# A recommendation tower on one core: a third operand in PSUM, a load on another queue, two more zero matmuls, and a top layer moved in the last tile

## The chip, the core and the metric

The kernel runs on one core of a Trainium2 chip. The core has five engines that run their own instruction streams and meet at semaphores: TensorE (PE; its weight loads are listed as PEld), VectorE (DVE), ScalarE (ACT), GpSimd (POOL) and SyncE (SP, which here only issues transfers). SBUF and PSUM are the on-chip memories, each with 128 partitions; PSUM, 8 banks of 512 float32 per partition, is where matmuls write. The metric is device microseconds (us) from one execution of the whole program; lower is better. The kernel before took 460.1 us (median of 3 runs, 460.09 to 461.55).

## The reference

2048 rows. For each row, 26 table rows of 32 numbers are gathered (`e`, 2048 x 26 x 32), two layers of products over pairs of fields are formed and summed over the 32 numbers, and a three-layer perceptron follows:

```python
e = jnp.stack([tbl_0[ids[:, 0]], ..., tbl_25[ids[:, 25]]], axis=1)
x1 = einsum('bik,bjk,hij->bhk', e, e, W1) + b1[None, :, None]
x2 = einsum('bik,bjk,hij->bhk', x1, e, W2) + b2[None, :, None]
z = sum(concatenate([x1, x2], axis=1), axis=-1)
h = concatenate([z, dense_ctx], axis=1)
h = maximum(h @ W_top1 + b_top1, 0)      # 272 -> 512
h = maximum(h @ W_top2 + b_top2, 0)      # 512 -> 256
y = h @ W_top3                           # 256 -> 1
```

Everything is float32; `H` is 128 for both pair layers.

## The kernel before, in words

**Tiles.** The 2048 rows are 16 tiles of 128 rows; two tiles (an even and an odd one, `u` = 0 and 1) are a block, and the top layers run once for a block (256 columns, `BOTH`), except in the last block, where they run once for each tile (`COLS[0]`, `COLS[1]`). Because the pair layers are summed over the 32 numbers, they are folded into sums over 32 x 32 products of fields, which matmuls form ("folded sums").

**A tile's path.** (1) POOL gathers 20 of the 26 fields, one indirect DMA for each (`gather`, L563), in three groups named by `ARRIVAL`: fields X to Y (8), Y to F (8), and C to X (4 of its 10; the other 6 fields of that third group are small tables, which DVE and PE look up with one-hot matrices, L1061 and L677). POOL waits only until the buffer `E[u]` of two tiles before has been transposed, so it runs ahead freely. (2) DVE transposes each group (`group_turned`, L1103) and multiplies fields with fields (`group_products`: L1114 one large product, L1122 the runs of small ones). For the first two groups it first copies the transposed fields into PSUM bank 7 (`fields`, L1110), and the products read one operand from SBUF and one from that copy; for the third group both operands are read from SBUF. (3) ACT spreads the transposed fields into a block-diagonal operand (`fill_blockdiag`, L930), group by group. (4) PE forms the sums of products: four octets a tile, each `rows0_sums` (L649, needs ACT's fill) and `rows1_sums` (L663, needs DVE's products); ACT copies them out (L898 to L915), and SP moves a few of them within SBUF (L519, L523). (5) PE runs the next tile's lookups (L677) and `z_sums`, 31 matmuls over all folded sums (L705); ACT copies z (L938). (6) Top layers: `top1` (L723 to L725, ACT L944), `top2` (L733, ACT L950), then DVE weights the result (L1138, L1141) and `top3` (L741) sums it; the last block uses `top3_direct` (L749) instead.

**The order of the work** is written out by hand, for each engine: `even_tile` puts `top1` of the block before between the octets, `odd_tile` puts `top2` there, and `last_tile` has its own order, on PE and on ACT. DVE's order in a tile is: the three groups in turn, then the one-hot matrices for the next lookup.

**The start.** ACT's queue issues three loads of its own: the row numbers of tile 0, a bias, and the row numbers of tiles 1 to 15 (`idx_all`, L844). SP's queue issues W1, then W2 in four parts (`W2_PARTS`, L475, which `V1` of L597 and L598 needs in that order), then constants, row numbers for the lookups, six small tables, and the dense inputs. PE runs 8 matmuls on zeros (L581) before the weights are there; their result is not used. Then PE, ACT and DVE combine W1 and W2 (L594 to L638) while tile 0's fields are gathered.

## Time and profile before

| what | value |
|---|---|
| median of 3 runs | 460.1 us |
| the profiled execution, its own time | 460.0 us |
| its span, first to last instruction | 458.2 us |
| PE busy | 447.9 us, 98% |
| PEld busy | 428.6 us, 94% |
| DVE busy | 338.4 us, 74% |
| ACT busy | 331.8 us, 72% |
| POOL busy | 315.0 us, 69% |
| POOL, idle between two gathers | 97.8 us in 321 places |
| chain that ended last | PE 62%, POOL 26%, issue 9% |
| mean granted TensorE clock | 0.996 |

How to read it: all engines are laid over each other, so a busy share says how full an engine is and not what sets the end. The chain that ended last is followed back from the last instruction, at each step to what released it. PE's busy time is that of pipelined matmuls with modelled ends. The gathers' idle time of 0.30 us each is not a wait for another engine: POOL needs it between two of them.

### The profile page before, as it was taken

How to read it: one execution, taken by the hardware profiler on the slowest of the kernel's cores; microseconds unless marked ns; L12 is line 12 of the kernel's file. 1: busy time of each engine (PE TensorE's matmuls, PEld its weight loads, DVE VectorE, ACT ScalarE, POOL GpSimd, SP SyncE). 2: the span in 40 equal slices, each digit the busy share in tenths (PEclk: the TensorE clock that was granted, in tenths of full speed). 3: DMA queues.
4: the chain of work that ended last, by engine and by line, in shares of the span. 5: the costliest groups of instructions: out<-in, count | busy, mean ns of one | idle time of the engine just before them, and what ended most of it. 6: DMA issues, size and time to landing. Idle time of an engine off the chain costs nothing.

```text
span 458.2 us, 11826 instructions
## 1 busy us (share of the span) xinstructions
PE 447.9 (98%) x4530; PEld 428.6 (94%) x4530; DVE 338.4 (74%) x614; ACT 331.8 (72%) x923; POOL 315.0 (69%) x326
## 2 busy tenths in 40 slices
PE   7999998989999999999999999999999999999997
PEld 7969998989999989999999999999999999999996
DVE  7599999695959498795959596977959595957000
ACT  4578978679686766878686777778676867677652
POOL 5787777777777777777777777777777777773000
PEclk8999999999999999999999999999999999999999
DMA  9635121211212121202111120212120121110000
GB/s 209 159 83 119 15 56 15 57 14 22 49 20 52 15 54 14 58 12 53 16 20 48 16 52 13 55 13 54 13 53 14 19 49 16 19 14 16 1 9 0
DMA packets 27247, 18.15 MB, mean 40 GB/s; under 512 B 11449, under 2 KB 24784, under 8 KB 27216
## 3 DMA queue, kind: packets, MB, share of 16 engines
q1 hardware_dynamic: 14688, 12.23, 9.8%
q0 software_dynamic: 10304, 5.30, 8.8%
q10 hardware_dynamic: 2224, 0.21, 0.4%
q8 instruction: 19, 0.31, 0.3%
q14 instruction: 12, 0.10, 0.1%
HBM read 15.90 MB, written 0.01 MB: 35 GB/s over the span
## 4 chain that ended last, share of the span: by engine, by line
PE 62%; POOL 26%; issue 9%; DVE 1%; DMA 1%; ACT 1%; ACTq 0%; DVEq 0%; POOLq 0%
POOL embedding_sb L563 26%; PE bank L663 18%; PE bank L705 17%; PE bank L649 11%; PE bank L733 5%; PE bank L677 5%; PE bank L723 2%; PE bank L724 2%; DMA idx_all_sb<-ids 1%; PE bank L741 1%; PE bank L725 1%; DMA embedding_sb<-tbl,idx_all_sb 1%; DVE shared_sb L1114 0%; DVE shared_sb L1122 0%; DVE shared_sb L1103 0%
## 5 line engine op out<-in xcount | busy, mean ns | idle before, releaser
L563 POOL DMA_INDIRECT embedding_sb<-tbl,idx_all_sb x322 | 314.8, 978 | 101.5 <-issue 97.8
L1061 DVE TENSOR_TENSOR one_hot_sb<-lookup_ids_sb,bank 125x2048 bf16<-125x2048 int32 (+1 forms) x30 | 115.2, 3882 | 0.0
L705 PE MATMUL bank<-sums_sb,shared_sb 128*128 128x128 f32 x992 | 114.6, 276 | 0.0
L705 PEld LDWEIGHTS bank<-sums_sb,shared_sb 128*128 128x128 f32 x992 | 112.0, 192 | 2.6 <-issue 2.6
L915 ACT ACTIVATE sums_sb<-bank 128x432 f32<-128x432 f32 x128 | 68.0, 531 | 38.6 <-PE bank L663 37.4
L907 ACT ACTIVATE sums_sb<-bank 32x96 f32<-32x96 f32 (+1 forms) x256 | 64.8, 253 | 3.0
L663 PE MATMUL bank<-blockdiag_sb,products_sb 128*128 128x108 f32 x512 | 64.5, 279 | 0.0
L663 PE MATMUL bank<-blockdiag_sb,shared_sb 128*128 128x108 f32 x512 | 64.5, 279 | 0.0
L663 PEld LDWEIGHTS bank<-blockdiag_sb,shared_sb 128*128 128x128 f32 x512 | 59.7, 192 | 0.0
L663 PEld LDWEIGHTS bank<-blockdiag_sb,products_sb 128*128 128x128 f32 x512 | 59.7, 192 | 0.0
L930 ACT ACTIVATE blockdiag_sb<-shared_sb 32x256 f32<-32x256 f32 (+1 forms) x96 | 43.6, 455 | 12.8 <-DVE shared_sb L1103 11.7
L930 ACT ACTIVATE blockdiag_sb<-products_sb 32x256 f32<-32x256 f32 (+1 forms) x96 | 43.6, 454 | 12.0 <-DVE products_sb L1103 10.9
L1103 DVE STREAM_TRANSPOSE shared_sb<-embedding_sb 128x256 f32<-128x256 f32 (+1 forms) x24 | 17.0, 708 | 39.4 <-DMA embedding_sb<-tbl,idx_all_sb 31.6
L649 PEld LDWEIGHTS bank<-blockdiag_sb,shared_sb 128*80 128x80 f32 x512 | 40.7, 152 | 4.3 <-issue 1.8
L649 PE MATMUL bank<-blockdiag_sb,shared_sb 128*80 128x44 f32 x512 | 41.1, 243 | 2.3 <-ACT blockdiag_sb L930 2.3
L649 PEld LDWEIGHTS bank<-blockdiag_sb,products_sb 128*80 128x80 f32 x512 | 40.2, 152 | 2.8 <-ACT blockdiag_sb L930 0.9
L649 PE MATMUL bank<-blockdiag_sb,products_sb 128*80 128x44 f32 x512 | 41.0, 243 | 0.7 <-ACT blockdiag_sb L930 0.7
L898 ACT ACTIVATE gram_sb<-bank 16x320 f32<-16x320 f32 x64 | 27.4, 428 | 18.9 <-PE bank L649 18.3
L1103 DVE STREAM_TRANSPOSE products_sb<-embedding_sb 128x256 f32<-128x256 f32 (+1 forms) x24 | 17.0, 709 | 31.5 <-DMA embedding_sb<-tbl,idx_all_sb 30.5
L677 PE MATMUL bank<-table_parts_sb,one_hot_sb 125*128 125x96 bf16 x840 | 38.2, 206 | 0.0
L677 PEld LDWEIGHTS bank<-table_parts_sb,one_hot_sb 125*128 125x128 bf16 x840 | 37.6, 98 | 0.0
L733 PE MATMUL bank<-top_activations_sb,w_top_sb 128*128 128x256 f32 (+1 forms) x144 | 30.6, 358 | 0.5 <-ACT top_activations_sb L944 0.5
(117 smaller groups left out, 508.3 us busy)
## 6 DMA issues: line engine op xcount, KB each, us to landing
lookup_ids_sb<-ids_lookup SPq DMA_DIRECT2D x15, 384.0 KB, 3.6
embedding_sb<-tbl,idx_all_sb POOLq DMA_INDIRECT x322, 2.4
w_top_sb<-w_top_in SPq DMA_DIRECT2D x2, 512.0 KB
sums_sb<-gram_sb SPq DMA_DIRECT2D x64, 16.0 KB
sums_sb<-w2t SPq DMA_DIRECT2D x1, 640.0 KB, 9.5
blockdiag_sb<-tbl SPq DMA_DIRECT2D x4, 156.2 KB
sums_sb<-w2t SPq DMA_DIRECT2D x1, 512.0 KB, 7.9
sums_sb<-gram_sb SPq DMA_DIRECT2D x32, 8.0 KB
```

The lines of the kernel that those rows point to most:

```text
L563: pool.indirect_dma_start(out=E[u][:, f * K:(f + 1) * K], out_offset=None, in_=tables[f], in_offset=bass.IndirectOffsetOnAxis(ap=idx_all[: ...
L649: mm = pe.matmul(bank[0:R0, T_BANK[r], b * Q4 * N0:(b + 1) * Q4 * N0], Q[u][:, 8 * o + b, 0:R0], BD[u][:, 8 * o + b, :, 0:N0], start=True, ...
L663: mm = pe.matmul(bank[0:R1, HALF_BANK[k], b * Q4 * N1:(b + 1) * Q4 * N1], Q[u][:, 8 * o + 4 * k + b, LO1:HI1], BD[u][:, 8 * o + 4 * k + b, ...
L677: mm = pe.matmul(looked_up[f], one_hot[:, c, :], table_parts[:, c].rearrange("p s k -> p (s k)"), start=(c == chunks_of(f)[0]), stop=(c == ...
L705: mm = pe.matmul(z, V[rows, V_AT[s], :], T[rows, s, COLS[u]], start=n in (0, Z2_SLABS), stop=n in (Z2_SLABS - 1, NS - 1))
L733: mm = pe.matmul(bank[:, TOP_BANK[c], 0:cols.stop - cols.start], wt2_sb[:, k, c * P:(c + 1) * P], h1_sb[:, k, cols], start=(k == 0), stop= ...
L898: act.activation(GSo[XYR:R0, o], rows0(o)[XYR:R0, 1:N0], ACT.Copy).then_inc(s_gram, 1)
L907: ins = act.activation(To[q * QUAD:(q + 1) * QUAD, u, o, S_1 + 1 + j:S_1 + 1 + j + n], sums[h * SPLIT:(h + 1) * SPLIT, 1 + c:1 + c + n], A ...
L915: act.activation(T1o[0:R1, u, o, k], bank[0:R1, HALF_BANK[k], 0:4 * Q4 * N1].rearrange("p (b q j) -> p j q b", b=4, q=Q4), ACT.Copy).then_ ...
L930: ins = act.activation(BD[u][rows, :, q, 1 + lo:1 + hi], Q[u][rows, :, field_columns(lo, hi)], ACT.Copy)
L1061: dve.tensor_tensor(one_hot[:, c:c + m * n, :].rearrange("p (f c) b -> p f c b", f=m), ids_sb[u][0:LR, i:i + m, :].unsqueeze(2).broadcast_ ...
L1103: dve.transpose(Q[u][:, :, field_columns(lo, hi)].rearrange("p b i -> p i b"), E[u][:, lo * K:hi * K].rearrange("p (i k) -> p i k", k=K)). ...
```

## The change

There are four edits.

1. `group_products`: the third group's ten fields are also copied into PSUM bank 7 after their transpose (`c_fields`, one more copy a tile, 16 in all), and the third group's products read one operand from there. The copies are counted by the same semaphore, so its counts go from 2 to 3 a tile.
2. The load of the row numbers of tiles 1 to 15 goes from ACT's queue to SP's queue, behind the four parts of W2 and ahead of the constants.
3. 10 zero matmuls instead of 8 at the start.
4. `last_tile`: octet 3 stands ahead of `top1`'s chunks 2 and 3 of tile 14; the second top layer of tile 14 is no longer ahead of `z_sums` but behind it, one chunk ahead of tile 15's `top1` and one behind, in banks 0 and 1 (`T_BANK`); one `top3_direct` for both tiles (four matmuls) stands at the end, with one copy of 256 results and one store.

```diff
--- before.py
+++ after.py
@@ -233,6 +233,7 @@
         Z_BANK = HALF_BANK[1]
         y_bank = bank[0:1, LOOKUP_BANK]
         fields = bank[:, 7, 0:K * NF].rearrange("p (b f) -> p b f", f=NF)
+        c_fields = bank[:, 7, 0:K * X].rearrange("p (b f) -> p b f", f=X)
         looked_up = {f: bank[:, LOOKUP_BANK, i * LW:(i + 1) * LW] for i, f in enumerate(RUN)}
         for i, f in enumerate(f for f in LOOKUP if f not in RUN):
             looked_up[f] = bank[:, TOP_BANK[1], i * LW:(i + 1) * LW]
@@ -380,7 +381,7 @@
         V_ACT = [i for i in range(QUADS) if i not in V_DVE]
         COLS = (slice(0, P), slice(P, BLK))
         BOTH = slice(0, BLK)
-        EVALS = BLOCKS - 1 + 2
+        EVALS = BLOCKS
 
         def strided(view, at, dims):
 
@@ -473,6 +474,8 @@
             sp.dma_start(w1_sb[:], w1).then_inc(s_w1load, 16)
             for n, (lo, hi) in enumerate(W2_PARTS):
                 sp.dma_start(w2_sb[:, lo:hi, :], w2t[:, lo:hi, :]).then_inc(s_w2load[n], 16)
+            sp.dma_start(idx_all[:, 1:TILES], ids.rearrange("(t p) f -> p t f", p=P)[:, 1:TILES]
+                         ).then_inc(s_idsrest, 16)
 
             def load_lookup_ids(t, u):
                 sp.dma_start(ids_sb[u][:], ids_lookup[bass.ds(t, 1)].broadcast_to([P, NL, P])
@@ -507,7 +510,6 @@
                                          dense_part[k][:, cols]
                                          ).then_inc(s_parts, 16)
 
-            y_tiles = out.rearrange("(t b) o -> t o b", b=P)
             y_pairs = out.rearrange("(g b) o -> g o b", b=BLK)
 
             def spread_gram(t, u):
@@ -547,8 +549,7 @@
             tile(BLOCKS - 2, 0)
             for t in range(TILES - 3, TILES):
                 tile(t // 2, t % 2, ids=False)
-            for u in range(2):
-                store(BLOCKS - 1 + u, y_tiles[TILES - 2 + u], COLS[u])
+            store(BLOCKS - 1, y_pairs[BLOCKS - 1], BOTH)
             sp.wait_ge(s_out, 16 * (EVALS + FREE))
 
         @block.gpsimd
@@ -577,7 +578,7 @@
 
 
             pe.wait_ge(s_warm[0], 1)
-            for i in range(8):
+            for i in range(10):
                 mm = pe.matmul(bank[:, 7, 0:P], own[:, 8, :], own[:, 8, :], start=True, stop=True)
             mm.then_inc(s_warm[1], 1)
 
@@ -706,11 +707,13 @@
                                    stop=n in (Z2_SLABS - 1, NS - 1))
                 mm.then_inc(s_z, 1)
 
-            def top1(e, done, cols, dense, chunks, single=False):
+            def top1(e, done, cols, dense, chunks, single=False, last=False):
 
                 width = cols.stop - cols.start
                 if chunks[0] == 0:
-                    if single:
+                    if last:
+                        pe.wait_ge(s_h1c, M1 * e)
+                    elif single:
                         pe.wait_ge(s_h2c, M2 * e)
                     else:
                         pe.wait_ge(s_yc, e + FREE)
@@ -724,13 +727,13 @@
                     pe.matmul(h, wt1_sb[:, 1, n], z_sb[:, 1, cols], start=False, stop=False)
                     pe.matmul(h, wt1d_parts[:, n], dense_parts[:, dense], start=False, stop=True).then_inc(s_h1, 1)
 
-            def top2(e, cols, chunks):
+            def top2(e, cols, chunks, banks=TOP_BANK):
 
                 if chunks[0] == 0:
                     pe.wait_ge(s_h1c, M1 * (e + 1))
                 for c in chunks:
                     for k in range(M1):
-                        mm = pe.matmul(bank[:, TOP_BANK[c], 0:cols.stop - cols.start],
+                        mm = pe.matmul(bank[:, banks[c], 0:cols.stop - cols.start],
                                        wt2_sb[:, k, c * P:(c + 1) * P], h1_sb[:, k, cols],
                                        start=(k == 0), stop=(k == M1 - 1))
                     mm.then_inc(s_h2, 1)
@@ -741,13 +744,14 @@
                 pe.matmul(to[:, 0:cols.stop - cols.start], ones_sb[:], h2_sb[:, 0, cols],
                           start=True, stop=True).then_inc(s_y, 1)
 
-            def top3_direct(e, cols):
-
-                pe.wait_ge(s_h2c, M2 * (e + 1))
+            def top3_direct(e):
+
                 pe.wait_ge(s_yc, e + FREE)
-                for k in range(M2):
-                    mm = pe.matmul(y_bank[:, 0:cols.stop - cols.start], wt3_sb[:, k:k + 1], h2_sb[:, k, cols],
-                                   start=(k == 0), stop=(k == M2 - 1))
+                for u in range(2):
+                    pe.wait_ge(s_h2c, M2 * (e + u + 1))
+                    for k in range(M2):
+                        mm = pe.matmul(y_bank[:, COLS[u]], wt3_sb[:, k:k + 1], h2_sb[:, k, COLS[u]],
+                                       start=(k == 0), stop=(k == M2 - 1))
                 mm.then_inc(s_y, 1)
 
             def octet(g, u, t, o):
@@ -789,15 +793,15 @@
                 octet(g, 1, t, 1)
                 top1(*earlier, (0, 1), single=True)
                 octet(g, 1, t, 2)
+                octet(g, 1, t, 3)
                 top1(*earlier, (2, 3), single=True)
                 top3(g - 1, BOTH, y_bank)
-                octet(g, 1, t, 3)
-                top2(e, COLS[0], range(M2))
                 z_sums(t, 1)
-                top3_direct(e, COLS[0])
-                top1(e + 1, TILES, COLS[1], slice(P * t, P * TILES), range(M1), single=True)
+                top2(e, COLS[0], (0,), T_BANK)
+                top1(e + 1, TILES, COLS[1], slice(P * t, P * TILES), range(M1), last=True)
+                top2(e, COLS[0], (1,), T_BANK)
                 top2(e + 1, COLS[1], range(M2))
-                top3_direct(e + 1, COLS[1])
+                top3_direct(e)
 
             pe.wait_ge(s_packed, 2)
             for i in V_AHEAD:
@@ -841,7 +845,6 @@
             tile_ids = ids.rearrange("(t p) f -> p t f", p=P)
             act.dma_start(idx_all[:, 0], tile_ids[:, 0]).then_inc(s_ids, 16)
             act.dma_start(w1_b1[:, F * F:F * F + 1], b1).then_inc(s_b1load, 16)
-            act.dma_start(idx_all[:, 1:TILES], tile_ids[:, 1:TILES]).then_inc(s_idsrest, 16)
 
             def round_parts(n):
 
@@ -944,10 +947,10 @@
                     act.activation(h1_sb[:, c, cols], bank[:, TOP_BANK[c % 2], 0:cols.stop - cols.start], ACT.Relu,
                                    bias=bt1_sb[:, c:c + 1]).then_inc(s_h1c, 1)
 
-            def copy_h2(e, cols, chunks):
+            def copy_h2(e, cols, chunks, banks=TOP_BANK):
                 for c in chunks:
                     act.wait_ge(s_h2, M2 * e + c + 1)
-                    act.activation(h2_sb[:, c, cols], bank[:, TOP_BANK[c], 0:cols.stop - cols.start], ACT.Relu,
+                    act.activation(h2_sb[:, c, cols], bank[:, banks[c], 0:cols.stop - cols.start], ACT.Relu,
                                    bias=bt2_sb[:, c:c + 1]).then_inc(s_h2c, 1)
 
             def copy_y(e, cols, frm=bank[0:1, TOP_BANK[0]]):
@@ -994,16 +997,15 @@
                 octet(g, 1, t, 1)
                 copy_h1(e, COLS[0], (0, 1))
                 octet(g, 1, t, 2)
+                octet(g, 1, t, 3)
                 copy_h1(e, COLS[0], (2, 3))
-                octet(g, 1, t, 3)
                 copy_y(g - 1, BOTH, y_bank)
-                copy_h2(e, COLS[0], range(M2))
                 copy_z(t, 1)
-                copy_h1(e + 1, COLS[1], (0,))
-                copy_y(e, COLS[0], y_bank)
-                copy_h1(e + 1, COLS[1], range(1, M1))
+                copy_h2(e, COLS[0], (0,), T_BANK)
+                copy_h1(e + 1, COLS[1], range(M1))
+                copy_h2(e, COLS[0], (1,), T_BANK)
                 copy_h2(e + 1, COLS[1], range(M2))
-                copy_y(e + 1, COLS[1], y_bank)
+                copy_y(e, BOTH, y_bank)
 
             round_parts(0)
             round_parts(1)
@@ -1106,24 +1108,25 @@
             def group_products(g, u, n, split=True):
                 lo, hi = ARRIVAL[n]
                 dve.wait_ge(s_et[u], 3 * g + n + 1 + FREE)
-                if n < 2:
-                    dve.tensor_copy(fields[:, :, lo - X:hi - X], Q[u][:, :, field_columns(lo, hi)]
-                                    ).then_inc(s_field, 1)
+                to = c_fields if lo == C else fields[:, :, lo - X:hi - X]
+                dve.tensor_copy(to, Q[u][:, :, field_columns(lo, hi)]).then_inc(s_field, 1)
+                if n == 2:
+                    dve.wait_ge(s_field, 3 * (2 * g + u + 1))
                 if n == 1:
-                    dve.wait_ge(s_field, 2 * (2 * g + u + 1))
+                    dve.wait_ge(s_field, 3 * (2 * g + u) + 2)
                     dve.tensor_tensor(
                         Q[u][:, :, 0:XYR].rearrange("p b (l m) -> p b l m", l=Y - X),
                         Q[u][:, :, field_columns(X, Y)].unsqueeze(3).broadcast_to([P, K, Y - X, F - Y]),
                         fields[:, :, Y - X:F - X].unsqueeze(2).broadcast_to([P, K, Y - X, F - Y]), ALU.mult)
                 if n == 0 and split:
-                    dve.wait_ge(s_field, 2 * (2 * g + u) + 1)
+                    dve.wait_ge(s_field, 3 * (2 * g + u) + 1)
                 for c, l, m, dims in group_runs(lo) if split else RUNS if n else ():
                     if split or (l < X) == (n == 2):
                         ins = dve.tensor_tensor(
                             strided(Q[u], c, [Q[u].ap[1], *([cs, k] for k, cs, _, _ in dims)]),
                             strided(Q[u], field_column(l), [Q[u].ap[1], *([a, k] for k, _, a, _ in dims)]),
                             strided(fields, m - X, [fields.ap[1], *([b, k] for k, _, _, b in dims)]) if l >= X else
-                            strided(Q[u], field_column(m), [Q[u].ap[1], *([b, k] for k, _, _, b in dims)]), ALU.mult)
+                            strided(c_fields, m, [c_fields.ap[1], *([b, k] for k, _, _, b in dims)]), ALU.mult)
                 if n == 2:
                     ins.then_inc(s_q1[u], 1)
 
```

PE, the end of the program, from the third top layer of the block before. `w_top2` is the second top layer, `w_top3` the third, L705 (L706 now) the 31 folded-sum matmuls. Before:

```order
L741 MATMUL bank<-top_activations_sb,ones_sb 1x256
L649 MATMUL bank<-blockdiag1_sb,shared_sb 80x44 x8
L663 MATMUL bank<-blockdiag1_sb,shared_sb 128x108 x8
L733 MATMUL bank<-top_activations_sb,w_top2_sb 128x128 x8
L705 MATMUL bank<-sums_sb,shared_sb 128x128 x31
L749 MATMUL bank<-top_activations_sb,w_top3_sb 1x128 x2
L723 MATMUL bank<-top_activations_sb,w_top1_sb 128x128
```

PE, the same stretch now, from that same third top layer on:

```order
L744 MATMUL bank<-top_activations_sb,ones_sb 1x256
L706 MATMUL bank<-sums_sb,shared_sb 128x128 x31
L736 MATMUL bank<-top_activations_sb,w_top2_sb 128x128 x4
L726 MATMUL bank<-top_activations_sb,w_top1_sb 128x128
```

The eight `w_top2` matmuls of tile 14 have left their place ahead of the 31; four of them now stand behind, and the other four stand behind tile 15's first layer, where the list has `w_top2` x12 and then `w_top3` x4 as its last rows.

DVE, the third group of an odd tile (`shared_sb` holds its products, `bank` is PSUM), from its transpose on. Before:

```order
L1103 STREAM_TRANSPOSE shared_sb<-embedding_sb 128x10x32 [waits embeddings_gathered1_2]
L1122 TENSOR_TENSOR shared_sb<-shared_sb 128x32x10 [waits embeddings_transposed1]
L1122 TENSOR_TENSOR shared_sb<-shared_sb 128x32x5
L1122 TENSOR_TENSOR shared_sb<-shared_sb 128x32x4 x2
L1122 TENSOR_TENSOR shared_sb<-shared_sb 128x32x16 x2
```

DVE, the same group now:

```order
L1105 STREAM_TRANSPOSE shared_sb<-embedding_sb 128x10x32 [waits embeddings_gathered1_2]
L1112 COPY bank<-shared_sb 128x320 [waits embeddings_transposed1]
L1114 ISA
L1125 TENSOR_TENSOR shared_sb<-shared_sb,bank 128x32x10 [waits fields_in_psum]
L1125 TENSOR_TENSOR shared_sb<-shared_sb,bank 128x32x5
L1125 TENSOR_TENSOR shared_sb<-shared_sb,bank 128x32x4 x2
L1125 TENSOR_TENSOR shared_sb<-shared_sb,bank 128x32x16 x2
```

One copy stands between the transpose and the six products, and the products now name `bank` as their second operand.

## Rows read from the trace of the kernel before

**Rows 1.** Timeline, PE at tiles 1, 5, 15: start, us, ..., [idle <-releaser].

```profile
70.19 1.31 PE L649 MATMUL bank<-blockdiag_sb,shared_sb 128*80 128x44 f32 x16 [1.23 <-ACT blockdiag_sb L930]
...
170.00 1.34 PE L649 MATMUL bank<-blockdiag_sb,shared_sb 128*80 128x44 f32 x16 [1.08 <-ACT blockdiag_sb L930]
...
422.40 1.28 PE L649 MATMUL bank<-blockdiag_sb,shared_sb 128*80 128x44 f32 x16
```

**Rows 2.** Timeline, ACT's fill of the third group, tiles 5 and 15.

```profile
167.96 1.99 ACT L930 ACTIVATE blockdiag_sb<-shared_sb 32x320 f32<-32x320 f32 x4 [2.85 <-DVE shared_sb L1103]
...
420.17 2.00 ACT L930 ACTIVATE blockdiag_sb<-shared_sb 32x320 f32<-32x320 f32 x4 [1.42 <-DVE shared_sb L1103]
```

**Rows 3.** Timeline, POOL and DVE around tile 5's second group.

```profile
157.22 0.94 POOL L563 DMA_INDIRECT embedding_sb<-tbl,idx_all_sb  x1 [0.31 <-issue]
...
161.05 0.67 DVE L1103 STREAM_TRANSPOSE shared_sb<-embedding_sb 128x256 f32<-128x256 f32 x1 [6.91 <-issue]
```

**Rows 4.** Timeline, tile 1's second group: POOL's last gather, DVE's transpose.

```profile
56.00 0.94 POOL L563 DMA_INDIRECT embedding_sb<-tbl,idx_all_sb  x1 [0.30 <-issue]
...
61.13 0.67 DVE L1103 STREAM_TRANSPOSE shared_sb<-embedding_sb 128x256 f32<-128x256 f32 x1
```

**Rows 5.** Timeline, DVE's third-group products of tile 1.

```profile
67.95 2.35 DVE L1122 TENSOR_TENSOR shared_sb<-shared_sb 128x320 f32<-128x320 f32 x6
```

**Rows 6.** Windows, gathers beside third-group products: window, length, POOL busy (count), PEclk.

```profile
46.84:49.46 2.62, 2.31 (x2) 1.00 0.11 16
...
sum 11.27, POOL 10.02; mean POOL 2.00
```

**Rows 7.** Groups by shape, DVE: xcount, busy us, mean ns, idle before.

```profile
L1122 DVE TENSOR_TENSOR products_sb<-products_sb,bank 128x512 f32<-128x512 f32 x16 | 10.8, 682 | 0.0
...
L1122 DVE TENSOR_TENSOR products_sb<-products_sb 128x512 f32<-128x512 f32 x16 | 10.3, 685 | 0.0
...
L1110 DVE COPY bank<-products_sb 128x256 f32<-128x256 f32 x16 | 6.8, 428 | 0.5
```

**Rows 8.** Timeline, PE at the start: after the zero matmuls, and waiting for W2.

```profile
5.96 0.62 PE L597 MATMUL bank<-w_sym_sb,sums_sb 128*128 128x208 f32 x2 [0.92 <-DVE w_sym_sb L1162]
...
8.01 0.67 PE L597 MATMUL bank<-w_sym_sb,sums_sb 128*128 128x208 f32 x2 [0.67 <-DMA sums_sb<-w2t]
```

**Rows 9.** Windows, all engines busy (x), PEclk, DMA share, GB/s.

```profile
8.50:11.80 3.30, 3.30 (x13) 3.25 (x12) 1.48 (x9) 0.82 (x2) 2.66 (x3) 0.50 1.26 268
24.00:26.00 2.00, 2.00 (x6) 0.88 (x5) 2.00 (x8) 2.00 (x5) 1.70 (x2) 1.00 0.02 9
```

**Rows 10.** DMA issues to 30 us: count, KB, us from issue to landing.

```profile
idx_all_sb<-ids ACTq DMA_DIRECT2D x1, 195.0 KB, 7.4
```

**Rows 11.** Timeline, POOL's longest gather, at the start.

```profile
22.44 2.90 POOL L563 DMA_INDIRECT embedding_sb<-tbl,idx_all_sb  x1 [0.30 <-issue]
```

**Rows 12.** Timeline, the end, PE and ACT.

```profile
440.54 1.97 PE L733 MATMUL bank<-top_activations_sb,w_top_sb 128*128 128x128 f32 x16
...
442.34 7.09 PE L705 MATMUL bank<-sums_sb,shared_sb 128*128 128x128 f32 x62
...
449.36 0.60 PE L749 MATMUL bank<-top_activations_sb,w_top_sb 128*1 128x128 f32 x4
...
450.24 0.46 PE L723 MATMUL bank<-top_activations_sb,w_top_sb 128*128 128x128 f32 x2 [0.28 <-ACT top_activations_sb L938]
...
452.54 0.22 PE L725 MATMUL bank<-dense_parts_sb,w_top_dense_parts_sb 96*128 96x128 bf16 x1
...
453.22 2.05 PE L733 MATMUL bank<-top_activations_sb,w_top_sb 128*128 128x128 f32 x16 [0.46 <-ACT top_activations_sb L944]
...
455.73 0.60 PE L749 MATMUL bank<-top_activations_sb,w_top_sb 128*1 128x128 f32 x4 [0.46 <-ACT top_activations_sb L950]
456.42 0.27 ACT L956 ACTIVATE y_sb<-bank 1x128 f32<-1x128 f32 x1 [0.75 <-PE bank L749]
```

**Rows 13.** Timeline, ACT's first rounding of the dense inputs.

```profile
27.93 0.45 ACT L852 ACTIVATE top_activations_sb<-top_activations_sb 128x320 bf16<-128x320 f32 x1
```

## The prediction

> **What bounds the kernel now.** I read the page first. PE is busy for nearly the whole span, so the question is where its few idle pieces are and what ends them. The list of waits gives them to ACT's fill of the block-diagonal operand, and the timeline shows where: 1.23 us ahead of tile 1's first octet and 1.08 us ahead of tile 5's [rows 1]. From 170.00 us until the last octet PE never waits again; at tile 15 the fill ends at 420.17 + 2.00 = 422.17, and PE starts at 422.40 [rows 1, 2]. So the program has three stretches. Up to tile 5 something upstream of the fill decides; from tile 5 to the last octet PE alone; in the tail a short chain of PE and ACT. A gain ahead of tile 5 moves the whole middle forward unchanged, as long as the fills of the later tiles come early enough too.
>
> What is upstream at tile 5? The chain of waits goes back from PE's start at 170.00 to the fill, 167.96 to 169.95 [rows 1, 2], to DVE's transposes and products from 161.05 on, ahead of which it had stood idle for 6.91 us, and from there to the gather that POOL started at 157.22, 3.83 us before [rows 3]. Before it stand only gathers, one every 1.25 us, back to the start. So tile 5 is set by POOL's pace. Tile 1 is different: its second-group transpose at 61.13 follows with no idle time, while its last gather of that group was started at 56.00 [rows 4], which by the same 3.83 us makes the data ready at 59.83. There DVE was 1.30 us late, not POOL.
>
> **The third group's operand in PSUM.** A gather takes 0.94 us [rows 3, 4], but the ones that run beside DVE's third-group products (six instructions in 2.35 us, for instance from 67.95 [rows 5]) take longer. I put windows around exactly those gathers in tiles 0 to 4, 9 gathers in five windows. Tile 0's window holds 2.31 us for two; all five hold 10.02 us [rows 6]. Nine undisturbed ones would be 9 x 0.944 = 8.50. So POOL loses 1.52 us to these products before tile 5. The products of the first two groups, which read one operand from PSUM, and their copies into PSUM stretch no gather in the timeline.
>
> The Trainium skill (SBUF — State Buffer, on the shared port pair) says that VectorE and GpSimd share one pair of SBUF ports, and that a VectorE operation with two SBUF inputs blocks a GpSimd operation that reads SBUF until it is done. By that rule the stretch of a gather ends with the running product, so it is at most the longest product, 0.69 us [rows 7], for one gather; the windows [rows 6], with 0.42 us for the two gathers of tile 0, agree.
>
> The edit takes away the case with two SBUF operands. I take the whole 1.52 us as gained on POOL's pace up to tile 5; the bounds are 0 (the stretch has another cause) and 1.52. Its price is on DVE: one more copy a tile. The 256-wide one takes 0.43 us [rows 7]; 320 wide I estimate 0.43 x 320/256 = 0.53 at most. The products themselves cost the same: 682 ns with a PSUM operand, 685 without, at 512 elements [rows 7]. The copy stands behind the transpose that releases ACT's fill, so it does not delay its own tile's fill. It does delay the products, on which only L663 waits: they would end 0.53 + 2.35 = 2.9 us after the transpose, and the fill, 2.0 us long, is followed by 1.1 us of L649 first, so 3.1. That cover holds by 0.2 us. For the next tile's work DVE's idle time, 6.91 us at tile 5 [rows 3], hides it, except at tile 1, where DVE is late: there tile 0's copy costs 0.53.
>
> **The start.** PE stands idle for 0.92 us behind the zero matmuls and for 0.67 us at 8.01, where the second part of W2 is not there yet [rows 8]. Then it runs at the lower level of its clock, 1.2 GHz: the granted clock is 0.50 from 8.5 to 11.8 us [rows 9], with PE busy all the time. At the upper level, 2.4 GHz, that work would take half as long, so those 3.3 us cost 1.65. The load of the later row numbers, 195 KB in small pieces, is under way for 7.4 us from its issue [rows 10], just beside W2. Behind W2 it no longer competes, so the wait of 0.67 us should go, and two more zero matmuls fill part of the other gap. If the clock then holds, PE is 0.67 + 1.65 = 2.3 us ahead; if neither comes true, 0. What then? The weights' copies on ACT and DVE, DVE's tile 0 and finally its transpose at 61.13 follow in one chain, so this reaches tile 1 less the 0.53 of the copy: 1.8. But POOL's data for that transpose are ready only at 59.83 - 0.42 (tile 0's stretch) = 59.41, so 61.13 - 59.41 = 1.7 us is the most. I take 1.7 for tile 1, as the clock at 1.2 GHz followed right on the two idle pieces; the other bound is 0.53 late.
>
> The Trainium skill (TensorE: Matmul & The Clock Gate, the warm-up part) warns that the number of slow matmuls at the start differs from run to run of the same kernel, because the monitor of the activity does not start with it. No run here shows that; it speaks against counting on the zero matmuls. By it the start gives anything between its two bounds, and tile 5 would come out between 0.55 and 1.5 us earlier.
>
> **The two together at tile 5.** PE could reach tile 5 at 170.00 - 1.08 = 168.92 without its wait, and 1.7 earlier with the gain at tile 1: 167.2. The fill would be there at 169.95 - 1.52 = 168.43. The later decides: PE starts at 168.5, **1.5 us earlier**, and POOL is still the one that sets it. Had the start brought nothing, PE would be there at 168.92 + 0.53 = 169.45, 0.55 earlier. Behind tile 5 the fills gain about 0.3 us with every further tile (1.52 over five windows), and PE only keeps its 1.5, so the 0.2 us between fill and octet at tile 15 grows. What could also shift is how POOL's gathers meet DVE's other SBUF-to-SBUF instructions at the start; one gather there takes 2.90 us [rows 11], 1.96 more than the rest. DVE's instructions move against the gathers if PE's start is quicker, so I give that a third of it, 0.7 us, either way.
>
> **The tail.** All durations from [rows 12]. Before: second layer of tile 14 at 440.54, folded sums at 442.34 (so 1.80 for the layer), L749 at 449.36 (7.02 for the sums), first layer of tile 15 at 450.24 (0.88 after the sums, which is ACT's copy of z with L749 under it), its last matmul at 452.54, done with 0.11 at 452.65, second layer at 453.22 (waited for ACT), L749 at 455.73, result copied at 456.42 + 0.27 = 456.69.
>
> After: octet 3 and the first layer's chunks with `top3` only change places, so the folded sums start at 440.54 and end at 447.56. Half the second layer, 0.90, then runs to 448.46, and z is ready at 447.56 + 0.88 = 448.44: the gap is filled. First layer 448.46 + 2.41 = 450.87. The other half to 451.77; ACT's four copies were done 2.98 after the layer's start before, that is 451.44, so no wait. Second layer of tile 15 and its wait, 2.51, to 454.28. L749 and the copy, 0.96, and 0.10 more for a copy of 256 results in place of 128, an estimate below the 0.27 of the whole copy: 455.34. That is **1.35 us earlier**. Octet 3 directly behind octet 2 costs nothing that I can find: even tiles run octets 2 and 3 like that without idle time. Bounds: 1.8 (the whole layer vanishes) and 0.9 (one of the halves runs into a wait of ACT).
>
> **The sum.** The profiled execution took 460.0 us, 0.1 below the median of the runs, 1.8 of it outside its span. 460.0 - 1.5 - 1.35 = 457.15; I say 457.2.
>
> **Rivals.**
> - *The clock falls anyway.* The two idle pieces ahead of the fall shrink but do not vanish. Then tile 1 gains little, PE reaches tile 5 about 0.55 earlier: 460.0 - 0.55 - 1.35 = 458.1. For it: part of the first gap stays. Against it: the wait for W2 was nearly half of the idle time [rows 8]. Chance 0.15.
> - *The stretch stays on POOL.* The change then does not do what it says: the new copy or the products still hold POOL up. Tile 5's fill stays at 169.95, and only the tail counts: 460.0 - 1.35 = 458.65. For it: nothing tells one operand's port from the other's but the comparison of groups. Against it: the copies of L1110 stand beside gathers of 0.94 us. Chance 0.07.
> - *More than forecast.* The gathers of the start meet other instructions more kindly by 0.7, tile 5 gets 2.2, and the tail 1.4: 456.4. Chance 0.10.
> - *Slower: SP's queue is held up.* The load now stands ahead of the constants, the small tables and the dense inputs. If its many small pieces hold SP's queue, ACT's first rounding, at 27.93 before [rows 13], waits for the tables, and with it DVE's whole chain to tile 1. Transfers take 2% of the DMA engines from 24 to 26 us [rows 9], so the tables are there by 24; a delay of up to 4 us costs nothing. PE at tile 5 can take 1.08 us more, the tail gives 1.35, so the kernel gets slower from a delay of 4 + 1.1 + 1.35 = 6.4 us on; at 8 us it would be 461.6. For it: SP issues in order, and 195 KB in small pieces is much for a queue. Against it: the load is done in 7.4 us even while it shares the engines with W2 [rows 10]. Chance 0.04.
>
> **How the numbers follow.** The forecast has 0.64, with its own range of 456.4 to 458.0. Below about 0.3%, which is 1.4 us, this kernel cannot be told from no change, so 458.7 is the border. The forecast, the clock rival and the better case are faster, and about a third of the second rival: with the odd shortfall taken off, 0.88. Same 0.08, slower 0.04. Range 456.0 to 458.9: it takes in the first three rivals.
>
> **What would show it.** Right: no third-group stretch, so gathers of 0.94 us beside L1125; POOL's gather for tile 5's second group 1.5 us earlier than 157.22; PE's first octet of tile 5 at 168.5, still with a small wait; granted clock 1.0 from 8 to 12 us and no wait for `w2t`; folded sums of the last tile directly followed by `w_top2`, no idle piece over 0.3 us until the last L753. Wrong: gathers beside the products still at 1.0 to 1.3 us, a clock of 0.5 after 8 us, PE waiting ahead of L664 for DVE's products, or ACT idle ahead of its first rounding because the tables are late.

## The result, and the profile after

The changed kernel takes 455.6 us (median of 7 runs, 454.8 to 457.2) where the kernel before took 460.1 beside it (7 runs): ratio 0.990, 95% interval 0.988 to 0.992. That is 1.6 us better than forecast and 0.4 below the range. The profiled execution took 454.83, with a span of 453.0; against the 460.0 of before it gained 5.2. It is the quickest of the seven. The ratios below leave out runs over 1.5% above the fastest of their kernel, here two of `e8_eight_zeros` (463.8 and 463.9 us, mean granted clock 0.985). The page's first part, engine busy and instructions:

```profile
PE 445.8 (98%) x4534; PEld 427.3 (94%) x4534; DVE 345.5 (76%) x630; ACT 331.4 (73%) x922; POOL 308.7 (68%) x326
```

DVE is 7.1 us busier (16 copies) and POOL 6.3 us less busy. Timeline of the kernel after, PE at tiles 1 and 5 (start, us, ..., [idle <-releaser]), then ACT's fill for tile 5, which answer to [rows 1, 2], and POOL's gather with DVE's transpose for tiles 1 and 5, which answer to [rows 3, 4]:

```profile
67.77 1.31 PE L650 MATMUL bank<-blockdiag_sb,shared_sb 128*80 128x44 f32 x16 [1.24 <-ACT blockdiag_sb L933]
...
166.33 1.28 PE L650 MATMUL bank<-blockdiag_sb,shared_sb 128*80 128x44 f32 x16
...
163.51 2.00 ACT L933 ACTIVATE blockdiag_sb<-shared_sb 32x320 f32<-32x320 f32 x4 [0.84 <-DVE shared_sb L1105]
...
54.28 0.94 POOL L564 DMA_INDIRECT embedding_sb<-tbl,idx_all_sb  x1 [0.30 <-issue]
58.73 0.65 DVE L1105 STREAM_TRANSPOSE shared_sb<-embedding_sb 128x256 f32<-128x256 f32 x1
...
154.16 0.94 POOL L564 DMA_INDIRECT embedding_sb<-tbl,idx_all_sb  x1 [0.30 <-issue]
156.60 0.67 DVE L1105 STREAM_TRANSPOSE shared_sb<-embedding_sb 128x256 f32<-128x256 f32 x1 [4.76 <-DMA embedding_sb<-tbl,idx_all_sb]
```

Tile 1 starts 2.42 us earlier and still waits for its fill; tile 5 starts 3.67 earlier and no longer waits: its fill ended at 165.51, 0.82 before. Tile 15 starts at 418.66, 3.74 earlier than in [rows 1]. From there to the last copy it is 32.86 us against 34.29: the tail's 1.43. So 3.74 + 1.43 = 5.2, all of it.

**The start.** Timeline of PE (first product, and the first 128x260 product, behind all that waits for W2), after and then before:

```profile
5.59 0.62 PE L598 MATMUL bank<-w_sym_sb,sums_sb 128*128 128x208 f32 x2 [0.35 <-DVE w_sym_sb L1165]
...
14.85 2.40 PE L595 MATMUL bank<-w_sym_sb,sums_sb 128*128 128x260 f32 x10
```

```profile
17.78 2.39 PE L594 MATMUL bank<-w_sym_sb,sums_sb 128*128 128x260 f32 x10
```

The gain there is 2.93 us: 0.37 because the first product comes earlier (5.96 in [rows 8]), 0.67 for the wait for `w2t`, which is gone, and 1.89, the rest, which the forecast gave to the clock. Part of it is chance: the first 128x260 product starts at 17.78, 17.64 and 16.86 in the three profiles with the start of before (`before`, `e1_operand`, `e5_tail`) and at 14.84 to 15.63 in the six with both start edits, so on average 2.15 us earlier. The windows of after show that stretch at the upper level (columns: PE, PEld, DVE, ACT, POOL busy with counts, granted clock, DMA share, GB/s):

```profile
4.40:8.50 4.10, 3.75 (x27) 3.56 (x27) 4.00 (x34) 2.85 (x3) 3.19 (x4) 1.00 1.13 306
8.50:11.80 3.30, 3.30 (x26) 3.30 (x25) 2.10 (x8) 1.23 (x3) 2.38 (x4) 1.00 1.27 198
```

In the same 3.3 us it does 26 products where [rows 9] has 13.

**The gathers.** Timeline of POOL and DVE in tile 1, before and then after:

```profile
68.48 1.03 POOL L563 DMA_INDIRECT embedding_sb<-tbl,idx_all_sb  x1 [0.30 <-issue]
69.82 1.29 POOL L563 DMA_INDIRECT embedding_sb<-tbl,idx_all_sb  x1 [0.30 <-issue]
```

```profile
65.52 0.94 POOL L564 DMA_INDIRECT embedding_sb<-tbl,idx_all_sb  x1 [0.30 <-issue]
65.52 0.49 DVE L1112 COPY bank<-shared_sb 128x320 f32<-128x320 f32 x1
66.05 2.31 DVE L1125 TENSOR_TENSOR shared_sb<-shared_sb,bank 128x320 f32<-128x320 f32 x6
...
66.77 0.94 POOL L564 DMA_INDIRECT embedding_sb<-tbl,idx_all_sb  x1 [0.30 <-issue]
68.01 0.94 POOL L564 DMA_INDIRECT embedding_sb<-tbl,idx_all_sb  x1 [0.30 <-issue]
```

No gather beside the third group's copy or products takes more than 0.95 us in the whole run; before, about twenty did, up to 1.46. **The tail**, timeline of after, PE and ACT, answers to [rows 12]:

```profile
436.74 7.19 PE L706 MATMUL bank<-sums_sb,shared_sb 128*128 128x128 f32 x62
443.77 1.06 PE L736 MATMUL bank<-top_activations_sb,w_top_sb 128*128 128x128 f32 x8
444.74 0.46 PE L726 MATMUL bank<-top_activations_sb,w_top_sb 128*128 128x128 f32 x2
...
447.10 2.90 PE L736 MATMUL bank<-top_activations_sb,w_top_sb 128*128 128x128 f32 x24
449.93 1.12 PE L753 MATMUL bank<-top_activations_sb,w_top_sb 128*1 128x128 f32 x8
...
451.15 0.37 ACT L959 ACTIVATE y_sb<-bank 1x256 f32<-1x256 f32 x1 [0.75 <-PE bank L753]
```

From the folded sums on the timeline has no idle piece of PE; the 0.28, 0.46 and 0.46 us of [rows 12] are filled.

### The profile page after: what moved, and what is told of

It reads as the page before. It is cut to its first block, busy times and chain, and to the rows that moved or that the text cites. A ratio compares the mean times of both kernels' runs of the same rounds, so it can differ in the third digit from the quotient of the medians.

```text
span 453.0 us, 11858 instructions
## 1 busy us (share of the span) xinstructions
PE 445.8 (98%) x4534; PEld 427.3 (94%) x4534; DVE 345.5 (76%) x630; ACT 331.4 (73%) x922; POOL 308.7 (68%) x326
## 4 chain that ended last, share of the span: by engine, by line
PE 84%; DVE 7%; SPq 4%; ACT 2%; DMA 2%; issue 1%; ACTq 0%
PE bank L664 24%; PE bank L706 23%; PE bank L650 15%; PE bank L678 7%; PE bank L736 6%; PE bank L726 3%; PE bank L727 3%; DMA top_activations_sb<-w_top_in 2%; DVE one_hot_sb L1063 1%; DVE products_sb L1125 1%; SPq L485 1%; DVE blockdiag_sb L1057 1%; ACT blockdiag_sb L933 1%; DVE shared_sb L1125 1%; PE bank L744 1%
## 5 line engine op out<-in xcount | busy, mean ns | idle before, releaser
L564 POOL DMA_INDIRECT embedding_sb<-tbl,idx_all_sb x322 | 308.5, 958 | 101.2 <-issue 97.8
L706 PEld LDWEIGHTS bank<-sums_sb,shared_sb 128*128 128x128 f32 x992 | 112.0, 192 | 3.1 <-issue 3.1
L706 PE MATMUL bank<-sums_sb,shared_sb 128*128 128x128 f32 x992 | 114.7, 276 | 0.0
L664 PE MATMUL bank<-blockdiag_sb,products_sb 128*128 128x108 f32 x512 | 64.5, 279 | 0.3 <-DVE products_sb L1125 0.3
L664 PE MATMUL bank<-blockdiag_sb,shared_sb 128*128 128x108 f32 x512 | 64.5, 279 | 0.0
L664 PEld LDWEIGHTS bank<-blockdiag_sb,products_sb 128*128 128x128 f32 x512 | 59.7, 192 | 0.4 <-DVE products_sb L1125 0.4
L664 PEld LDWEIGHTS bank<-blockdiag_sb,shared_sb 128*128 128x128 f32 x512 | 59.7, 192 | 0.0
L1125 DVE TENSOR_TENSOR shared_sb<-shared_sb,bank 128x128 f32<-128x128 f32 (+5 forms) x176 | 48.3, 347 | 0.6
L1125 DVE TENSOR_TENSOR products_sb<-products_sb,bank 128x128 f32<-128x128 f32 (+7 forms) x169 | 47.8, 354 | 0.5
```

What stands on the lines that cost most here:

```text
L564: pool.indirect_dma_start(out=E[u][:, f * K:(f + 1) * K], out_offset=None, in_=tables[f], in_offset=bass.IndirectOffsetOnAxis(ap=idx_all[: ...
L664: mm = pe.matmul(bank[0:R1, HALF_BANK[k], b * Q4 * N1:(b + 1) * Q4 * N1], Q[u][:, 8 * o + 4 * k + b, LO1:HI1], BD[u][:, 8 * o + 4 * k + b, ...
L706: mm = pe.matmul(z, V[rows, V_AT[s], :], T[rows, s, COLS[u]], start=n in (0, Z2_SLABS), stop=n in (Z2_SLABS - 1, NS - 1))
L1125: ins = dve.tensor_tensor(strided(Q[u], c, [Q[u].ap[1], *([cs, k] for k, cs, _, _ in dims)]), strided(Q[u], field_column(l), [Q[u].ap[1], ...
```

## Experiments

Theory A, after the result: each edit acts where the forecast put it, and the forecast went wrong in what sets tile 5. Rivals: the gathers' stretch is not due to the second SBUF operand; the start's gain is the zeros'; the gains simply add. Ratios are to the kernel before on the same chip, with 95% intervals; times in us. A gain "by the ratio" is one minus the ratio, times 460.

| kernel | edits | median (runs) | ratio | interval |
|---|---|---|---|---|
| `e1_operand` | 1 | 458.85 (10) | 0.9957 | 0.9932–0.9982 |
| `e2_load` | 2 | 458.13 (5) | 0.9962 | 0.9948–0.9976 |
| `e3_zeros` | 3 | 459.55 (12) | 0.9997 | 0.9977–1.0018 |
| `e4_start` | 2, 3 | 459.50 (10) | 0.9982 | 0.9968–0.9996 |
| `e5_tail` | 4 | 459.17 (10) | 0.9971 | 0.9954–0.9987 |
| `e10_operand_start` | 1, 2, 3 | 456.76 (5) | 0.9933 | 0.9919–0.9947 |
| `e8_eight_zeros` | 1, 2, 4 | 457.33 (7, of which 5 in the ratio) | 0.9920 | 0.9900–0.9940 |
| `e13_eight_zeros_again` | 1, 2, 4 | 456.90 (12) | 0.9919 | 0.9891–0.9946 |
| the changed kernel | all | 455.61 (7) | 0.9897 | 0.9876–0.9919 |
| `e12_changed_again` | all | 455.44 (4) | 0.9894 | 0.9876–0.9912 |
| `e7_copy_unused` | all, products from SBUF | 457.83 (5) | 0.9932 | 0.9907–0.9958 |
| `e9_tile0_sbuf` | all, tile 0 without copy | 456.39 (5) | 0.9908 | 0.9893–0.9923 |
| `e11_load_late` | all, load still later | 457.20 (6) | 0.9933 | 0.9915–0.9952 |

**The operand alone, and the copy without its use.** `e1_operand` is the kernel before with the DVE hunks of the change. `e7_copy_unused` keeps the new copy and takes its use away:

```diff
-                            strided(c_fields, m, [c_fields.ap[1], *([b, k] for k, _, _, b in dims)]), ALU.mult)
+                            strided(Q[u], field_column(m), [Q[u].ap[1], *([b, k] for k, _, _, b in dims)]), ALU.mult)
```

> Edit 1 alone on the kernel before. Theory A (two limits one behind the other: DVE's chain into tile 1, then PE's own 98.6 us to tile 5, against POOL's gathers; the later one sets tile 5): the gathers lose their stretch, so tile 5's fill could end 1.7 us earlier, but the copy in tile 0 makes tile 1 start 0.5 us later (70.7), and from there PE reaches tile 5 at about 169.3, 0.7 us earlier and without a wait: 459.4. Theory B (the edits add up, each with its own share of the 3.7 us that tile 5 gained): tile 5 at about 168.3, 1.7 us earlier: 458.4.

> The changed kernel, but the third group's products read both operands from SBUF again; the copy into PSUM is still made and not read. Theory A with the second SBUF operand as the cause of the stretch: gathers beside the products take 1.0 to 1.3 us again, POOL loses about 1.5 to 1.7 us up to tile 5, tile 5's fill ends at about 167.2 and PE starts there, 0.9 us later than in the changed kernel, 456.5. Rival (the stretch went because the products moved in time): no gather over 0.97 us beside the products, and 455.6 as the changed kernel.

The operand alone gives 2.0 us by the ratio (0.43% of 460) and 1.5 by the medians. In its profile tile 1 starts at 70.60 and tile 5 at 169.15 without a wait, as theory A said (70.7 and 169.3). In `e7_copy_unused` 1.6 us (by the ratios, whose intervals overlap a little) to 2.2 us (by the medians) of the whole gain are gone again, with the copy still made, and the stretch is back. That is more than its theory had (456.5): from tile 1's last second-group gather to tile 5's it takes 101.69 us against 99.88 in the changed kernel, and the data of tiles 2 and 5 landed late as well (3.57 and 3.10 us behind their last gather; why is said below). Timeline of `e7_copy_unused`, DVE and POOL in tile 1:

```profile
66.84 2.39 DVE L1125 TENSOR_TENSOR shared_sb<-shared_sb 128x320 f32<-128x320 f32 x6
...
68.11 1.34 POOL L564 DMA_INDIRECT embedding_sb<-tbl,idx_all_sb  x1 [0.30 <-issue]
69.75 0.94 POOL L564 DMA_INDIRECT embedding_sb<-tbl,idx_all_sb  x1 [0.30 <-issue]
```

So the stretch comes from the second operand's place, and not from the copy's time or the shift of DVE's work. The copy's price at tile 1 can be read closely: from the first 128x260 product to tile 1 it is 52.41 to 52.43 us before and in `e2_load`, `e3_zeros` and `e5_tail`, which have no copy, and 52.91 to 52.96 in the changed kernel (both profiles), `e1_operand`, `e7_copy_unused`, `e11_load_late` and `e13_eight_zeros_again`: 0.51.

**The start.** `e2_load` moves the load alone, `e3_zeros` changes `range(8)` to `range(10)` alone, `e4_start` does both.

> Edits 2 and 3 alone (load of the later row numbers behind W2, ten zero matmuls). Theory A: PE's start is 2.9 us earlier and tile 1 starts at about 67.3, but the gathers keep their stretch beside the third group's products and set tile 5: they gain only what the start gives them, 0.3 us from the earlier first row numbers and up to 1.0 from fewer stalls, so tile 5 starts between 168.7 and 169.7 after a wait of over 2 us: 458.8 to 459.8. Theory B: tile 5 at 167.1 to 167.6, 457.2 to 457.7.

> The kernel before with the second edit alone: the later row numbers are loaded by SP's queue behind w2t, eight zero products, copy-free operand as before. Theory (each part acts where its trace put it): ScalarE's queue issues one load less ahead of W1 and the first row numbers, so the first products start near 5.6 and the first gather near 3.86 (5.96 and 4.17 before); tile 1 starts 0.3 to 0.4 us earlier than the clock alone would make it, and tile 5 is still set by POOL's gathers; the median falls by 0.3 to 0.6 us. Rival (the start's gain is the zeros'): nothing, within 0.2 us of the kernel before. Rival (SP's queue is the later one now): dense inputs land later, ScalarE waits 0.3 to 0.8 us for w_top_in at L852 or next to it, and the median is not below that of before.

> The kernel before with the third edit alone: ten zero products instead of eight ahead of the first weights. Theory (the clock's rise at the start is mostly a matter of chance, the tenth zero only bridges the wait for W1): the first 128x260 product starts between 14.9 and 17.8 according to the rise that this execution gets, and the median falls by 0 to 0.5 us. Rival (the zeros decide the clock): the clock is full from the first weights on in nearly all executions, the first 128x260 product starts near 15.2, and the median falls by 0.8 us or more, what the second and third edits gave together.

The load alone gives 1.75 us, more than any theory on record had; its profiled execution is the slowest of its five runs and doesn't show where. The zeros alone give nothing that can be told, and both together 0.8. The intervals of 0.8 and 1.75 overlap, so how much the start gives without the operand stays open between them. In `e4_start` tile 5 starts at 168.81, as theory A said, but behind a wait of 0.91 us and not of over 2. SP's queue has a price, as the slower rival said, but a small one. Timeline of `e4_start`, ACT's first rounding of the dense inputs:

```profile
26.45 0.47 ACT L853 ACTIVATE top_activations_sb<-top_activations_sb 128x320 bf16<-128x320 f32 x1 [0.82 <-DMA top_activations_sb<-w_top_in]
```

The same wait is 0.50 in `e10_operand_start`, 0.30 in the changed kernel and none before [rows 13] or in `e2_load`, whose start came later. The way from the first 128x260 product to tile 1 is longer than it should be by 0.48 in `e4_start` and by 0.15 in `e10_operand_start`, and by nothing with 0.30: the first 0.35 us of the wait are hidden and the rest is paid. It doesn't explain why `e4_start` is behind `e2_load`: at tile 5 both wait for POOL's data (0.91 and 0.94 us), which swallows what tile 1 lost, and in the profiled executions `e4_start` is the quicker one.

**The load still later.** In `e11_load_late` it stands behind the dense inputs:

```diff
-            sp.dma_start(idx_all[:, 1:TILES], ids.rearrange("(t p) f -> p t f", p=P)[:, 1:TILES]
-                         ).then_inc(s_idsrest, 16)
...
+            sp.dma_start(idx_all[:, 1:TILES], ids.rearrange("(t p) f -> p t f", p=P)[:, 1:TILES]
+                         ).then_inc(s_idsrest, 16)
             load_lookup_ids(1, 1)
```

> The changed kernel with the load of the later row numbers on SP's queue behind the small tables and dense inputs instead of ahead of the constants. Theory: in the changed order ACT's first rounding waits for those inputs (0.30, 0.38 and 0.82 us in three traces) and DVE's chain into tile 1 with it; from the first 128x260 weight matmul to tile 1's start it takes 52.5 us instead of 52.9, so 0.4 us less in all. Rival: POOL waits for the row numbers at tile 1's first gather (35.6 us) or something else is late next, and the time stays.

A miss. The wait on `w_top_in` is gone, but the path to tile 1 is as long as with it (52.93 us from the first 128x260 product): 0.30 us lay within the 0.35 that are hidden. By the medians it is 1.8 us slower than `e12_changed_again` beside it. In the profiled execution a fall of the clock behind tile 1 (below) accounts for 3.2 us, and without it the time would be 455.4; the four runs with a mean clock of 1.00 (456.6 to 457.3) have no profile, and the cause of their 1.5 us stays open.

**The tail alone.** `e5_tail` is the kernel before with the fourth edit.

> Edit 4 alone. Both theories: tile 5 and tile 15 start as before (170.0 and 422.4), and the stretch from there to the last copy is 1.4 us shorter: 458.7. Rival: the tail gains less alone, since the fold of the block before (DVE) ends later against octet 3: a wait ahead of the L741 matmuls would show.

1.3 us by the ratio; in the profiled execution tile 15's start to the last copy is 32.86 us, as in the changed kernel to 0.01. The tail's edit works by itself and adds to the others: `e10_operand_start` has the other three and is 1.2 us (medians) to 1.7 us (ratios) slower than the changed kernel.

**Do the others add?**

> The changed kernel without its last edit: operand in PSUM, row numbers behind w2t, ten zeros, the tail as before. Theory (POOL's gathers free of their stretch are what lets a better start reach the end): 98.55 us from tile 1's start to tile 5's as in the changed kernel, 252.35 from there to tile 15, the tail as in the kernel before, 1.3 to 1.4 us longer than the changed one; median 456.6 to 457.2, so more than the sum of the first edit's gain (2.0) and that of the second and third (0.8) below the kernel before. Rival (the gains add): 457.3 to 457.8. Rival (the last edit gains by the others, not these by each other): 457.6 or more.

456.76, so 3.1 us by the ratio: more than the first edit (2.0) and the second and third (0.8) together, as expected. That they are more than a sum isn't shown by the times: the interval is 2.4 to 3.7, and with 1.75 for the load alone 3.1 would be less than the sum. The profiled executions tell more. From tile 1's start to tile 5's it takes 98.55 or 98.56 us in `e1_operand`, `e10_operand_start`, `e12_changed_again`, `e13_eight_zeros_again` and the changed kernel, without a wait at tiles 3 to 5. Without the first edit's effect it is 99.8 (before), 99.9 (`e5_tail`), 100.2 (`e3_zeros`), 100.5 (`e4_start`, `e2_load`) and 100.8 (`e7_copy_unused`), with waits of 0.4 to 1.4 us at tile 3, tile 5 or both. What a quicker start gives is lost there if POOL's data are late. The operand in PSUM is no guarantee: `e9_tile0_sbuf`, which has it from tile 1 on, takes 100.2, with waits of 0.16 and 1.13 us.

**Eight zeros in the changed kernel,** run twice, as `e8_eight_zeros` and `e13_eight_zeros_again`, and the changed kernel again beside the first:

> The changed kernel with 8 zero matmuls instead of 10. If the two extra ones keep the clock up, the clock falls and rises again in this run as it did in the kernel before (1.5 to 2 us on tile 1's start in such a run) and the median is 0.5 to 1 us above the changed kernel's. Rival (the moment of the clock's rise is chance and the two extra change little): same as the changed kernel within 0.5 us, and a single rise of the clock.

> The changed kernel once more, beside the three below on the same chip. Ratio to the kernel before about 0.990. The moment at which the clock rises at the start differed in every trace so far (from before the first instruction to 10.6 us); theory A reads tile 5's start as 98.55 us behind tile 1's, whatever tile 1's start is.

> The changed kernel with eight zero products in place of ten, a second set of runs. Theory (the two more zeros decide nothing; the two long runs of the first set were falls of the clock behind tile 1's wait, by chance): first 128x260 product between 14.9 and 17.4 us by the rise that the execution gets, 52.95 us from there to tile 1, 98.55 from tile 1 to tile 5 where the clock doesn't fall, and a median within 0.7 us of the changed kernel's, 455.3 to 456.3. Rival (with the gathers' stretch gone, the two zeros pay): 456.8 to 457.6, as in the first set.

The median of the first set lies 1.9 us above that of `e12_changed_again`, beyond both forecasts; its profile shows one late rise of the clock, near 10.8 us, and not a fall and a rise at the start. The median of the second set (456.90) lies in the rival's range and outside the theory's, though the theory's path came true in the profiled execution (first 128x260 product at 16.96, 52.93 us to tile 1, 98.56 to tile 5). The runs fall in two heaps. With eight zeros 7 of the 17 that count in the ratios are at 455.2 to 456.0, 7 at 456.9 to 457.3, and 3 above 458; with ten, 9 of 11 are at 454.8 to 456.1 and 2 at 457.0 and 457.2. Windows of `e13_eight_zeros_again`'s profiled execution, which lies in the upper heap:

```profile
5.60:9.90 4.30, 4.29 (x15) 4.21 (x16) 3.53 (x37) 1.74 (x3) 3.39 (x4) 1.00 1.18 298
9.90:17.00 7.10, 7.10 (x52) 7.10 (x50) 2.75 (x6) 2.47 (x6) 5.27 (x7) 1.00 0.75 100
```

PE is busy through 5.6 to 9.9 and does 15 products, where the changed kernel does 27 in 4.1 us: the record of the clock names its level only from its rise at 9.93 on, and before that the count shows the lower level, 1.2 GHz. In the changed kernel's profile the rise is at 4.39. All fourteen profiles point the same way. The first two 128x208 products take 1.03 to 1.06 us together in five of the six with eight zeros, whose rise comes at 9.5 to 10.8; in the sixth, the kernel before, they take 0.62, but the clock falls again [rows 9]. With ten zeros they take 0.59 to 0.62 in seven of eight, with no fall at the start, and 0.95 in the eighth (`e7_copy_unused`). So the early rise is much more frequent with two more zeros, though the lower heap of the eight-zero runs suggests that it occurs without them. It is worth 1.0 us by the ratios here (1.2 in the first set), with intervals that overlap, and nothing that can be told in `e3_zeros`, where in the profiled execution tile 3 waits 1.35 us for its fill whatever the start gave.

`e8_eight_zeros` was profiled with another event. Timeline of PE at tile 1, and the windows behind it:

```profile
70.26 1.31 PE L650 MATMUL bank<-blockdiag_sb,shared_sb 128*80 128x44 f32 x16 [1.22 <-ACT blockdiag_sb L933]
71.39 2.98 PE L664 MATMUL bank<-blockdiag_sb,shared_sb 128*128 128x108 f32 x16
74.16 2.28 PE L650 MATMUL bank<-blockdiag_sb,shared_sb 128*80 128x44 f32 x16
```

```profile
72.50:79.00 6.50, 6.50 (x38) 6.50 (x38) 6.50 (x3) 3.35 (x10) 4.86 (x6) 0.50 0.11 15
```

Behind the idle 1.22 us the granted clock falls to 0.50, from 72.2 to 79.1, and tile 2 comes 3.2 us later. The profiled run of `e11_load_late` has the same fall (70.4 to 77.3).

**Tile 0 without the copy.** The forecast named tile 0's copy as 0.53 us on the path to tile 1. `e9_tile0_sbuf` leaves it out and lets tile 0's products read SBUF:

```diff
-            group_products(0, 0, 2)
+            group_products(0, 0, 2, sbuf=True)
```

> The changed kernel with tile 0's third group alone as before the change (no copy, both operands in SBUF). DVE's chain into tile 1 is 0.5 us shorter; POOL loses 0.4 us beside tile 0's products. Tile 1 starts 0.5 us earlier; tile 3's fill had 0.4 us of slack and sets it now, so 0 to 0.4 us in all: between 455.2 and 455.6.

No gain: 456.39, not below the changed kernel. Tile 1 gained only 0.1 us of the 0.5, since ACT waited 0.76 us for `w_top_in` here: from the first 128x260 product it is 52.82 us. Timeline of `e9_tile0_sbuf`, POOL and DVE for tile 5's second group:

```profile
155.44 0.94 POOL L564 DMA_INDIRECT embedding_sb<-tbl,idx_all_sb  x1 [0.30 <-issue]
...
159.73 0.67 DVE L1105 STREAM_TRANSPOSE shared_sb<-embedding_sb 128x256 f32<-128x256 f32 x1 [6.55 <-DMA embedding_sb<-tbl,idx_all_sb]
```

The data come 4.29 us behind the start of their last gather, and PE waits 1.13 us at tile 5. That is the step at which the forecast failed, seen a second time: a landing that is late by itself. No version beat the changed kernel.

## Why the prediction was wrong, point by point

**The failed step: 3.83 us from a gather to its data.** The forecast read it at tile 5 [rows 3] and used it at tile 1 as well. Timeline of before at tile 3, POOL and DVE:

```profile
106.69 0.95 POOL L563 DMA_INDIRECT embedding_sb<-tbl,idx_all_sb  x1 [0.30 <-issue]
...
109.08 0.68 DVE L1103 STREAM_TRANSPOSE shared_sb<-embedding_sb 128x256 f32<-128x256 f32 x1 [4.87 <-DMA embedding_sb<-tbl,idx_all_sb]
```

It is 2.39 here, and 2.3 to 2.5 in 12 of the 14 tiles from 2 to 15; only tiles 5 (3.83) and 6 (3.21) are late. The DMA view of before shows what held tile 5's data up. Queues, packets, MB and share, from 158.5 to 159.5 us and then from 159.9 to 160.7:

```profile
q0 software_dynamic: 30, 0.02, 8.8%
q8 instruction: 1, 0.02, 8.5%
...
q0 software_dynamic: 34, 0.02, 17.3%
```

A gather has 32 packets. Those of the gather at 157.22 start from 158.86 on, but only 30 of them; the other two come from 159.94 on, together with the 32 of the next gather. Between lies one transfer of 16 KB on the queue that the profile calls `instruction`, from 158.60 to 159.95. The data landed 1.10 us behind its end. The Trainium skill (DMA: Bandwidth & Descriptors, Anatomy of one DMA) gives a transfer issued by GpSimd a fixed cost of about 2.0 us, most of it the receipt of the last write; the 2.39 of this row, counted from the start of the gather, are near that, and the 3.83 would have been suspect by it. Two conclusions hung on it:

- *The cap at tile 1.* With 2.39, the data are ready at 56.00 + 2.39 = 58.4 and not at 59.83. DVE was 2.7 us late there, not 1.30, and the cap of 1.7 on the start's gain did not exist. (No run measures the landing there, as DVE comes later than the data.) In the changed kernel the gather also starts at 54.28, 1.72 us earlier in place of the 0.42 forecast, so even 3.83 would have set no cap.
- *What sets tile 5.* Of the 3.83 us, 1.44 were one late landing and not POOL's pace. In the changed kernel it is 2.44: there the 16 KB transfer starts 2.03 us behind the gather, when its packets are already on their way. The forecast had the fill at 168.43 and it ended at 165.51. Of these 2.9 us the landing is 1.39 and POOL's pace, below, 1.54; either alone would have left PE waiting at tile 5 by more than half a microsecond.

By the forecast's own sum with 2.39: PE could be at tile 5 at 168.92 - 1.8 = 167.1, the fill at 169.95 - 1.52 - 1.44 = 167.0, so 2.9 us earlier in place of 1.5, and 460.0 - 2.9 - 1.35 = 455.75 against the median of 455.6. That this comes so close is partly luck, as the next two points were off as well in the profiled execution, the quickest of its seven.

**The start, 2.3 forecast, 2.93 measured.** The wait for `w2t` and the clock were right in kind (0.67 and 1.65 against 0.67 and 1.89), though in `e12_changed_again`, the same kernel, a wait of 0.29 us for `w2t` stays. Against the average gain of 2.15 us over the profiles the forecast's 2.3 was the right size, and the 2.93 are partly luck. The term left out is 0.37: the later row numbers also held up W1 and tile 0's row numbers, whose first gather starts at 3.86 instead of 4.17. What the forecast took as the likely course, the clock holding, is a matter of frequency. The forecast named the warning of the Trainium skill (TensorE: Matmul & The Clock Gate, Part 1) that the number of slow matmuls at the start differs from run to run; the heaps of the eight-zero runs, 1.5 us apart, agree with it.

**POOL, 1.52 forecast, 3.06 measured** (157.22 to 154.16). Removed stretch is 1.76 of it (0.42 ahead of tile 1's last second-group gather, 1.34 from there to tile 5's), 0.31 the earlier first gather, and 0.99 the gathers of the start, which met DVE's instructions more kindly; the forecast had allowed 0.7 for that on either side. The last is partly luck: in `e12_changed_again` the same gather of tile 1 starts 0.44 us later, at 54.72. The mechanism was right: `e1_operand`, with no gather stretched beside these products, and `e7_copy_unused`, with the stretch back, show it from both sides. That POOL still sets tile 5 was wrong: the changed kernel has 0.82 us to spare.

**The copy, 0.53 forecast, 0.51 measured** at tile 1; the copy itself takes 0.49. The products beside it take 2.31 us. The cover of 0.2 us ahead of L664 did not hold at tile 0, where PE waits 0.32 for them at 46.26; it costs nothing, since tile 1 waits for DVE anyway, and it occurs in no other tile.

**The tail, 1.35 forecast, 1.43 measured.** Step by step: half the second layer 0.97 against 0.90, first layer 2.36 against 2.41, no wait of PE in either place.

**SP's queue held up.** The mechanism exists, with a wait of 0.2 to 0.8 us where 6.4 would decide. The forecast's 4 us of slack did not: ACT's first rounding waited for `w_top_in` at 25.1, once it stood there 2.9 us earlier. **The clock falls anyway** and **the stretch stays** did not come true; the best case forecast (456.4) was the nearest, though only part of its reason, the kinder gathers, came true.

## What to carry to other kernels

A landing time is a distribution: before a duration of one tile is carried to another, read the same pair of rows in four or five tiles, and above all where the program waits, since a wait is where an odd value is likely to be found. Then read in the DMA view what else is moved beside the late transfer. When two resources take turns at one point (here DVE at tile 1 and POOL's data at tile 5), work out each one's slack from typical values, because an edit that frees one pays only as far as the other has room: here the start paid in full only with the operand changed. An operand that VectorE reads from PSUM instead of SBUF costs a copy, and gives gathers on GpSimd their undisturbed pace.
